# Moving the norm matmuls of a softmax bound into the middle of the next projection group

## The diff under test

A norm group no longer stands between two groups of the stream. The group after it is begun first, in the bank whose turn it is; after its eighth matmul the four norm matmuls run in the other bank, and then the second half of the group. The norm group no longer takes a turn of its own: the next group after the interrupted one uses the norm's bank. The order of the evictions on VectorE and ScalarE follows. For stage C, three loads move: b_O, from the start of head 15 to head 9; the second bias, from the start of head 15 to its step 14; and the first tile of x, from the end of head 14 to behind the first load of z in head 15.

```diff
+def fill_pieces(h):
+    pieces, guest = [], None
+    for key in fill_groups(h):
+        if key[0] in ("NK", "NQ"):
+            guest = key
+        elif guest:
+            pieces += [(key, 8, False), (guest, 1, True), (key, 8, True)]
+            guest = None
+        else:
+            pieces.append((key, COST[key[0]][0], True))
+    return pieces
...
     bank_of, before = {}, {}
-    last_two = [(-1, "FK", 0), (-1, "FK", 1)]
+    user, turn = [(-1, "FK", 0), (-1, "FK", 1)], 0
     for h in range(H):
-        for k, i in fill_groups(h):
-            bank_of[(h, k, i)] = fb[len(bank_of) % 2]
-            if len(last_two) >= 2:
-                before[(h, k, i)] = last_two[-2]
-            last_two.append((h, k, i))
+        for (k, i), _, _ in fill_pieces(h):
+            if (h, k, i) in bank_of:
+                continue
+            bank_of[(h, k, i)] = fb[turn]
+            before[(h, k, i)] = user[turn]
+            user[turn] = (h, k, i)
+            if k != "NK" and k != "NQ":
+                turn = 1 - turn
...
         def filler():
             for h in range(H):
-                for kind, i in fill_groups(h):
-                    if (h, kind, i) in before:
-                        s, v = freed(*before[(h, kind, i)])
-                        e.wait_ge(s, v)
+                begun = {}
+                for (kind, i), count, _ in fill_pieces(h):
+                    if (kind, i) in begun:
+                        for _ in range(count):
+                            next(begun[(kind, i)])
+                            yield
+                        continue
+                    s, v = freed(*before[(h, kind, i)])
+                    e.wait_ge(s, v)
...
-                    yield from group(kind, i, bank_of[(h, kind, i)], wk1, wq1, wv1, sqb)
+                    begun[(kind, i)] = group(kind, i, bank_of[(h, kind, i)], wk1, wq1, wv1, sqb)
+                    for _ in range(count):
+                        next(begun[(kind, i)])
+                        yield
...
-                if h == H - 1 and k == 0:
+                if h == 9 and k == 20:
                     e.dma_start(bobc, bo_h.ap().partition_broadcast(128)).then_inc(s_bo, 16)
+                if h == H - 1 and k == 14:
                     e.wait_ge(nq_mm, H)
                     e.dma_start(fbbc, fb_h.ap().partition_broadcast(128)).then_inc(s_fbb, 16)
...
-                if h == H - 2 and g == 3:
-                    load_x2(0)
                 if h == H - 1 and g == 0:
                     load_z(0)
+                    load_x2(0)
```

More of the change, by code:

```diff
@@ L56 @@
         "NQ": (1, 1.5), "AL": (1, 4.0), "P": (16, 1.0)}
+def fill_pieces(h):
[9 more added lines that the diff above has]
+    return pieces
 def fill_pace(h):
-    groups = fill_groups(h)
+    groups = fill_pieces(h)
     split = len(groups)
@@ L65, in fill_pace @@
     elif h >= H - 4:
-        split = groups.index(("NQ", 0)) + 1
+        split = groups.index((("NQ", 0), 1, True)) + 1
     spans = [(groups[:split], 0.0, 21.0 if h == H - 1 else 30.0), (groups[split:], 21.0 if h == H - 1 else 30.0, 39.0)]
     if h < H - 4:
-        total = sum(COST[k][0] * COST[k][1] for k, _ in groups)
+        total = sum(m * COST[key[0]][1] for key, m, _ in groups)
         spans = [(groups, 0.0, 39.0 if h == 0 else total / max(5.1, total / 39.0))]
@@ L72, in fill_pace @@
     for part, lo, hi in spans:
-        total = sum(COST[k][0] * COST[k][1] for k, _ in part)
+        total = sum(m * COST[key[0]][1] for key, m, _ in part)
         spent = 0.0
-        for k, i in part:
-            for m in range(COST[k][0]):
+        for key, count, last in part:
+            for m in range(count):
                 step = min(STEPS - 1, int(lo + spent * (hi - lo) / total))
                 counts[step] += 1
-                spent += COST[k][1]
-            ends[step].append((k, i))
+                spent += COST[key[0]][1]
+            if last:
+                ends[step].append(key)
     return counts, ends
```

## The computation

```python
def attn(x):
    q, k, v = (jnp.einsum('bpd,hde->bphe', x, W) + b for W, b in ((W_Q, b_Q), (W_K, b_K), (W_V, b_V)))
    scores = jnp.einsum('bqhe,bkhe->bhqk', q, k) / sqrt(128)
    scores = jnp.where(causal, scores, -1e5)
    z = jnp.einsum('bkhe,bhqk->bqhe', v, softmax(scores))
    return jnp.einsum('bqhe,hed->bqd', z, W_O) + b_O

def ffn(x):
    alpha = mean(abs(weight), axis=1, keepdims=True)
    return jnp.einsum('bsi,oi->bso', x, where(weight >= 0, 1, -1) * alpha) + bias

x = x + layernorm(attn(layernorm(x)))
x = x + layernorm(ffn(layernorm(x)))
```

## Baseline

| | |
|---|---|
| time, median of 3 runs | 1448.9 us (1447.27 to 1449.58) |
| the profiled execution | 1447.57 us, span of its slowest core 1445.8 us |
| granted TensorE clock, by core | 0.994 to 0.996 |
| TensorE (PE) busy | 1394.4 us, 96% |
| TensorE weight loads (PEld) | 807.9 us, 56% |
| VectorE (DVE) busy | 726.4 us, 50% |
| ScalarE (ACT) busy | 617.7 us, 43% |
| GpSimd (POOL) busy | 226.5 us, 16% |
| chain that ended last | PE 89%, DMA 4%, DVE 2%, issue 2%, POOL 2%, ACT 1% |

### Profiler output for the unedited kernel

The page is one execution under the profiler, slowest core; times in us unless marked ns, Lnnn a source line. Parts: engine busy times, 40 slices in busy tenths (PEclk is TensorE's granted clock), DMA queues, the critical chain, the costliest instruction groups (busy, mean ns, idle before and its releaser), DMA issues.

```text
span 1445.8 us, 28246 instructions; the slowest of 8 cores (1441.4 to 1445.8 us)
## 1 busy us (share of the span) xinstructions
PE 1394.4 (96%) x9608; PEld 807.9 (56%) x9608; DVE 726.4 (50%) x1414; ACT 617.7 (43%) x1029; POOL 226.5 (16%) x355
## 2 busy tenths in 40 slices
PE   3899999999999999999999999999999999999997
PEld 2664756656656566576565665666444444444443
DVE  4752335435444454342122221223877777787777
ACT  2545555454555555555545565664212212122122
POOL 4961101111021111110111222123000000000000
PEclk9999999999999999999999999999999999999999
DMA  8861224234233422511321475428434434444512
GB/s 260 260 164 36 42 59 100 59 107 88 67 99 50 119 63 57 114 37 23 60 38 27 73 130 99 82 37 265 87 102 128 121 102 117 132 98 102 136 47 99
DMA packets 124376, 140.41 MB, mean 97 GB/s; under 512 B 103760, under 2 KB 104912, under 8 KB 114896
## 3 DMA queue, kind: packets, MB, share of 16 engines
q1 hardware_dynamic: 115040, 101.91, 24.9%
q0 software_dynamic: 9200, 36.70, 14.8%
HBM read 124.96 MB, written 29.36 MB: 107 GB/s over the span
## 4 chain that ended last, share of the span: by engine, by line
PE 89%; DMA 4%; DVE 2%; issue 2%; POOL 2%; ACT 1%; DVEq 0%; SPq 0%; ACTq 0%; POOLq 0%
PE fb L267 29%; PE fb L274 12%; PE sc L426 10%; PE zb L357 8%; PE sc L337 8%; PE zb L414 7%; PE fb L414 7%; PE zb L426 3%; DMA r<-x 2%; POOL r L831 2%; PE fb L282 1%; PE fb L289 1%; PE sc L414 1%; DMA zs<-ws 1%; DMA ws<-wk 1%
## 5 line engine op out<-in xcount | busy, mean ns | idle before, releaser
L731 ACT ACTIVATE ws<-sc,mneg 128x512 bf16<-128x512 f32 (+3 forms) x640 | 395.1, 623 | 395.0 <-PE sc L337 389.9
L267 PE MATMUL fb<-r,ws 128*128 128x512 bf16 x1920 | 478.5, 379 | 3.9 <-ACT ws L709 2.8
L267 PEld LDWEIGHTS fb<-r,ws 128*128 128x128 bf16 x1920 | 184.9, 98 | 175.1 <-issue 8.3
L854 POOL TENSOR_TENSOR ws<-ws,tri_sb 128x128 bf16<-128x128 bf16 x256 | 115.2, 453 | 753.8 <-ACT ws L731 753.1
L357 PE MATMUL zb<-ws 128*128 128x129 bf16 x2176 | 227.7, 220 | 0.3 <-POOL ws L854 0.2
L357 PEld LDWEIGHTS zb<-ws 128*128 128x128 bf16 x2176 | 169.6, 98 | 93.9 <-issue 6.1
L337 PE MATMUL sc<-ws 128*128 128x512 bf16 (+3 forms) x640 | 221.0, 347 | 0.6 <-ACT ws L731 0.6
L274 PE MATMUL fb<-ws,r 128*128 128x256 bf16 x1536 | 197.1, 273 | 2.7 <-DVE ws L450 2.6
L494 DVE RECIPROCAL rz<-zb 128x2 f32<-128x2 f32 x128 | 21.8, 170 | 327.6 <-PE zb L357 327.5
L274 PEld LDWEIGHTS fb<-ws,r 128*128 128x128 bf16 x1536 | 149.1, 98 | 37.1 <-issue 5.8
L426 PE MATMUL sc<-r 128*128 128x512 fp8e4 x720 | 160.3, 379 | 0.0
(11 more groups left out here) (102 smaller groups left out, 1200.2 us busy)
## 6 DMA issues: line engine op xcount, KB each, us to landing
r<-x SPq DMA_DIRECT2D x23, 1024.0 KB, 7.9
r<-fwt SPq DMA_DIRECT2D x16, 1024.0 KB, 6.2
out<-ws SPq DMA_DIRECT2D x15, 1024.0 KB, 4.7
zs<-ws SPq DMA_DIRECT2D x64, 128.0 KB, 2.5
r<-wo POOLq DMA_DIRECT2D x16, 512.0 KB, 12.6
ws<-x SPq DMA_DIRECT2D x8, 1024.0 KB, 7.6
ws<-wk POOLq DMA_DIRECT2D x15, 512.0 KB, 5.2
ws<-wq POOLq DMA_DIRECT2D x15, 512.0 KB, 5.3
```

What stands on the lines that cost most here:

```text
L267: ins = e.matmul(bank[:], w[:, c * 128:(c + 1) * 128], lnT[:, c, i * 512:(i + 1) * 512], start=(c == 0), stop=(c == NCH - 1))
L731: e.activation(P[n % NPT][:, c0:512], sc[n % 3][:, c0:512], AF.Exp, bias=mneg[h % 2][:, 0:1], scale=C_ATTN).then_inc(t_exp, 1)
L854: e.tensor_tensor(blk, blk, tri[:], ALU.mult).then_inc(t_msk, 1)
```

## Forecast, written ahead of the run

TensorE, busy 96% of the span, was taken to bound the kernel. Terms: -6.3 (norm waits) - 1.3 (z wait) + 6.4 (late evictions) = -1.2 us, thus 1447.7 us, range 1438 to 1452.

## Measured

About level: a run takes 0.34% more time than it did.

The changed kernel takes 1453.28 us against 1448.63 us: 4.65 us slower, ratio 1.0034 with a 95% interval of 1.0023 to 1.0044. The time lies 1.3 us above the range of the prediction. Two of its eight executions (1669 and 1680 us) fell into the chip's slower state, and every ratio here compares fast executions alone.

The account below looks back on a forecast made before the run.

Parts of the forecast that it names:

- The gain in the heads: Norm matmuls inside a group: the next group's bank wait goes, estimated 0.2 us per key norm, 0.3 us per query norm.
- the new wait: Heads 1 to 8: TensorE stands before the fifth V group until 510.3, net 0.8 us lost a head, 6.4 us.
- this chain: Heads 1 to 8, VectorE: norm's maximum, sign step, then eviction freeing the fifth V group's bank; all an estimated 1.1 us later.
- the slack: Heads 1 to 8, kernel before: 0.2 us between the end of VectorE's eviction and the fifth V group's start.
- the strongest way to a slower time: Late eviction costs 1.3 us a head, 10.4 us; hidden terms give nothing: 1456 us at worst, about 1454 with half.
- the heads without sign steps: Outside heads 1 to 8: gains of 0.3 us for seven query norms, 0.60 or 0.2 us per key norm.
- 0.60 us waits behind the key norms of heads 12 to 14: Next group waits for its bank behind these three key norms; the waits go, 1.8 us gained.
- the wait of the first projection for z: Stage C's start: wait for a transposed z load, queued behind x and bias loads moved away; 1.3 us gained.

## Looking back

### Why the prediction was wrong

**Main cause.** The change is slower because in heads 1 to 8 VectorE now evicts the interrupted V group (the third, in whose middle the query norm runs) too late. In its program order the norm's chain and a sign step stand ahead of that eviction, and the norm itself comes later, so the fifth V group waits 1.35 us for its bank, eight times, 10.8 us. With that one sign step put behind the eviction, and all else of the change kept, the wait is gone, a head falls from 59.16 to 57.63 us and the kernel takes 1442.64 us instead of 1453.28 us, faster than the kernel before (ratio 0.9953, 0.9935 to 0.9971). In the kernel before the same move of the sign step does nothing (58.20 us a head, ratio 0.9993, 0.9984 to 1.0003). So the loss is not the price of four norm matmuls in the middle of an accumulation: that placement by itself takes a head from 58.20 to 57.63 us.

The Trainium skill's page "PSUM — Partial Sum Buffer", in the section "Engine vs sequencer instructions", calls VectorE's queue strictly first in, first out. The trace agrees: TensorE had finished the interrupted group some 3 us before, yet its eviction follows the sign step (its last operation runs from 568.75 to 569.44 us, the eviction starts at 569.36 us), and by then TensorE had summed the next group too and stood waiting for the bank.

**The gain in the heads was sized right.** The prediction gave 0.2 us to a key norm and 0.3 us to a query norm, 0.5 us a head. With the late eviction out of the way it is 58.20 - 57.63 = 0.57 us.

**The failed step: the size of the new wait.** The prediction saw this chain. It had the norm, and with it the eviction, come 1.1 us later than before, while the bank had come free 0.2 us before the fifth group wanted it (the slack). It counted a net loss of 0.8 us a head (its own figures, 510.3 less 509.4, give 0.9), or 0.6 us with the key norm's gain, 4.8 us over eight heads. Measured is 59.16 - 58.20 = 0.96 us from one query norm to the next, and 7.8 us over the eight heads. Without the late eviction a head takes 57.63 us, so the wait costs 59.16 - 57.63 = 1.53 us: 1.35 us of idle TensorE in the rows and, for the rest, overlap of the matmul ahead of it, which lasts 0.27 us where the next would start 0.11 us after it. The prediction's figures imply 0.8 + 0.3 = 1.1 us. Two sizes were off. The maximum now begins 1.76 us behind the eviction of the second V group (563.32 to 565.08) where it began 0.46 us behind it (504.03 to 504.49), so the norm came 1.30 us later and not 1.1 us; the eviction in the kernel before is this row:

```profile
504.03 0.42 DVE L450 TENSOR_TENSOR ws<-fb,ws 128x256 bf16<-128x256 f32 x1 [0.31 <-PE fb L274]
```

And the fifth group starts only 0.14 us after the eviction's end (569.36 + 0.42 = 569.78 to 569.92 us), so most of the slack of 0.2 us was no slack. Together that is 1.30 - 0.2 + 0.14 = 1.24 us net, and with the 0.3 us that TensorE saves ahead of the closed bank 1.54 us, which fits the 1.53 us. The sentence that gave 1.3 us a head as the strongest way to a slower time, about 1454 us, described what happened in these heads; as the likeliest case it was set too mild. That its total comes so near to 1453.28 us is in part luck, since it holds no loss at the end of stage B.

**Other heads gave back less.** For the heads without sign steps the prediction had 4.7 us. On core 7 the first head, heads 9 to 11 and the late heads with the stage's end gave 0.61 + 1.29 + 0.81 = 2.7 us, and the last term holds 0.3 us of a longer wait at the stage's end, so about 3.0 us. The 0.60 us waits behind the key norms of heads 12 to 14 are gone from the rows, but those heads shortened by about 1.1 us where 2.7 us were counted (three key norms of 0.6 and three query norms of 0.3). New short waits took their place, too short for the waits' rows. By the starts of core 7's matmuls, from the query norm of head 12 to that of head 13, the eight norm matmuls with what follows them take 0.66 us less (1.33 to 0.67 us) and the 128 matmuls of the half-V groups 0.55 us more (7.28 to 7.83 us); the whole takes 51.35 us instead of 51.45 us. A half-V group lasts only some 0.9 us. The interrupted group and the two behind it now start 0.28, 0.18 and 0.23 us after the matmul before, where 0.06 us is usual, each 0.14 to 0.15 us after VectorE's last read of the bank. So here too the banks come free too late, and the prediction had no such wait.

**The end of stage B gave nothing.** The prediction took 1.3 us for the wait of the first projection for z. That wait is gone on every core, but ahead of the score before it TensorE now stands 1.6 to 3.8 us, where the trace shows no semaphore, engine or load that it waits for. With the three loads for stage C back in their old places this wait goes, that for z comes back, and the kernel takes 1452.86 us, the same within the scatter. So the wait belongs to the places of the loads.

The path is not shown by a run, but the trace points to one. The page's DMA queue q8 is of the kind "instruction"; its 83 packets of 16 KB make one for about 230 of TensorE's 19216 matmuls and weight loads. In the kernel before, and with the loads back, the last such packet ahead of the first projection starts 5.3 to 7.2 us before it. In the changed kernel that packet starts only 2.8 to 3.4 us before it. On core 3 none starts for the 13.8 us up to 986.5 us, while the other queues move 2.16 MB, the moved loads among it; then one does (queue, kind, packets, MB, share of 16 engines; first 972.7 to 986.5 us, then 986.5 to 988 us):

```profile
q1 hardware_dynamic: 2887, 1.66, 49.5%
q0 software_dynamic: 127, 0.50, 24.2%
...
q8 instruction: 1, 0.02, 4.4%
```

In the kernel before, a stretch of the same length that ends as far ahead of the first projection has two of them:

```profile
q8 instruction: 2, 0.03, 1.2%
```

On all eight cores of the changed kernel the score starts 1.5 to 1.7 us after that packet has landed, however long the wait. So TensorE most likely stood for its own instructions, held up behind the moved loads.

Together, on core 7: 3.0 us too little counted as lost in heads 1 to 8, 1.7 us too much gained in the others, and 1.6 us at the stage's end (+0.3 where -1.3 was counted). That turns -1.2 us into the +5.1 us of its trace.

### What to carry to other kernels

Before moving work on the engine that sets the time, follow the engine that releases its buffers in program order: list what it does between the moved work and the next release, and compare the end of that list with the moment the buffer is wanted. A slack of 0.2 us is no slack, and time saved in front of a late release is not gained. The repair can be to move one unrelated piece of the releasing engine's list behind the release, which here was worth 10.6 us and made the change a gain. That repair and the loads in their old places were not run together.

### What the runs showed of the hardware that was not expected

A wait near the first projection can cost more than itself. In the changed kernel cores 1, 3 and 6 stood 2.7, 2.4 and 3.8 us ahead of the last score before that projection, and the granted clock fell to a mean of 0.88 over the stretch from 982 to 996 us, while on the five cores that stood 1.6 to 1.9 us it stayed at 1.00. The rows of cores 3 and 7 for that stretch (busy us of PE, PEld, DVE, ACT and POOL with their counts, granted clock, DMA share, GB/s):

```profile
982.00:996.00 14.00, 11.51 (x106) 7.45 (x104) 2.07 (x8) 6.06 (x11) 7.00 (x14) 0.88 0.91 193
```

```profile
982.00:996.00 14.00, 12.29 (x127) 8.40 (x126) 3.52 (x10) 7.50 (x12) 7.18 (x15) 1.00 1.07 224
```

Core 3 took 22.11 us from the first projection to the second tile's, core 7 20.80 us: 1.3 us more, behind a wait 0.8 us longer. The slowest core of the kernel with the loads put back shows the same behind its wait of 3.1 us for z:

```profile
991.00:995.00 4.00, 4.00 (x17) 1.79 (x15) 0.00 (x0) 0.69 (x1) 4.00 (x8) 0.50 1.26 92
```

A granted clock of 0.50 is the lower of the two levels, 1.2 GHz, for the whole of these 4 us. The Trainium skill's page "TensorE: Matmul & The Clock Gate", in "Part 1: The HAM clock gate", says that the clock is set by how busy the engine has recently been; the rows agree in that it fell only behind such a wait. The length of the wait does not settle it alone: with the loads put back, core 4 stood 2.8 us for z and kept 1.00. In the kernel before, no core stood longer than 1.4 us there, and all kept 1.00. Since the slowest of eight cores sets the time, a wait whose length differs from core to core is paid at its longest.
